# Node sums of a GNN kernel made by GpSimd in place of VectorE, and a buffer freed by its store's own semaphore

## Chip, cores and metric

One core of one Trainium2 chip. The metric is the device time of one execution in microseconds (us), median of several runs. The engines are TensorE (PE; its weight loads are shown as PEld), VectorE (DVE), ScalarE (ACT), GpSimd (POOL) and SyncE (SP), which here issues nearly all DMAs. SBUF is the memory on the chip, PSUM the accumulators that PE writes.

## What is computed

Three gated steps of a graph network on x (8 samples, 1024 nodes, 256 features), and a residual with layer norm:

```
h = x
for _ in range(3):
    a_in  = adj @ h ;  a_out = adj @ h            # both matrices are adj
    av = concat(a_in, a_out)
    z  = sigmoid(lin(av, w3) + lin(h, u3))
    r  = sigmoid(lin(av, w4) + lin(h, u3))
    hv = tanh(lin(av, w5) + lin(r * h, u5))
    h  = (1 - z) * h + z * hv
out = layernorm(x + h)
```

## The kernel before

**Precision.** Every float32 operand is kept as two halves, `hi` (rounded by ACT) and `lo` (the rest, a subtraction on DVE: whole minus `hi`), and every product is three matmuls, hi·hi, lo·hi and hi·lo, of 128x512 elements. In names below, a "split" is such a pair.

**Turns.** A turn is one step of one sample. Two samples of a pair take turns alternately, so there are 6 positions (`pos` 0 to 5) per pair and 24 turns, g = 0 to 23. Turn 0 stands by itself, turns 1 to 18 are three passes of a loop whose body is pos 1 to 5 of one pair and pos 0 of the next, turns 19 to 23 stand behind it. A turn is *fresh* where it has a new sample's x to prepare, at pos 0 and pos 5, and *final* where a sample has just been finished: pos 5, and pos 0 of all pairs but the first. I call pos 0 of the second to fourth pair (turns 6, 12 and 18) the boundaries.

**The product adj @ h** is a Strassen-Winograd scheme of 2 x 2 blocks. Its seven block products are `block_products` (line 601 on, the matmuls at line 504). They need four sums of blocks of the nodes, made in the turn before:

```
T1 = B12 - B11     T2 = B22 - T1     T4 = B21 - T2     T3 = B22 - B12
```

`sums_of_nodes` (line 1191) makes T1, T2 and T4 and `T3_sum` (line 1212) T3, all on DVE. They live in three buffers, `held_1` (T1), `held_2` (T2, then T3 once T2's low half is made) and `held_5` (T4). The same three buffers hold partial products P1, U2 and P5 in the next turn's first part, so T1 may be made once C11 is whole, T2 once C12 is whole, and T4 once the low half of C(1,1) is made. B.. are read from `x_in` in a fresh turn, else from `h_nodes`, which an exchange of 16 DMAs (line 364, from SP) fills.

**What PE does in a turn:** the seven block products, 84 matmuls; for each of the two column chunks c the gate R(c): 12 products with u3 (low and high halves of h), then 12 with w4, which wait for the splits C(c,0) and C(c,1) of the aggregate (line 642); then Z(0), V(0) of the aggregate, Z(1), V(1) of the aggregate, and V of r*h (line 660). In turn 0 the aggregate comes from `half_A` (line 528) and R has w4 before u3.

**What the other engines do around the change.** DVE, in `half()` (line 1164): block transposes of h, the updated h, `C11`, splits, `C22`; in a fresh turn `blocks_of_next_x` (line 1122), four transposes of `x_in` into the buffer `x_res`, for which it waits until `x_res` is free (line 1126); then `C12`, the split of h(1), and the low halves of C(1,1) (from held_5), C(0,1) and C(1,0) (from PSUM). After `half()` come the sums, the low halves of B11, T1 and T2, r*h of chunk 0, T3, the low halves of B21 and B22, r*h of chunk 1, and in a final turn the residual into `x_res`, its statistics and variances. ACT runs along with the high halves: `B11_hi`, `T1_T2_hi`, the gate r(0), `B21_B22_hi`, r(1), z(0) and so on (line 911 on). POOL only normalises the finished sample in place, in `x_res` (8 operations of 128x256, line 467), issues its store (line 471), waits for it to land, and clears a scrap tile, `large_home`, with a memset (line 474): that memset's semaphore, `s_res_free`, is what DVE and SP wait for before they write `x_res` again. All orders are written out by hand in each engine's program; each engine works through its own in order.

Of the kernel before, what the change touches and what calls it, by code (L numbers as in the profile page):

```python
# [45 lines left out]
ALU = mybir.AluOpType  # L46
# [17 lines left out]
def gnn_program(nc, x, adj, w3_w, w3_b, u3_w, u3_b, w4_w, w4_b, w5_w, w5_b, u5_w, u5_b, out):  # L64
# [12 lines left out]
    with ExitStack() as ctx:  # L77
# [3 lines left out]
        def sem(name):  # L81
            return ctx.enter_context(nc.semaphore(name))
# [65 lines left out]
        s_xres = sem("x_res_loaded")  # L148
        s_stored = sem("stored")
        s_end_stored = sem("last_rows_stored")  # L150
        s_res_free = sem("x_res_free")
        s_A11 = sem("A11_saved_or_loaded")
        s_A22 = sem("A22_saved_or_loaded")
        s_ident0 = sem("ident_zeroed")
# [189 lines left out]
        def _(sp):  # L344
# [10 lines left out]
            def load_x_res(n):  # L355
                sp.dma_start(x_res[:], nat(x, n)).then_inc(s_xres, DMA)
# [35 lines left out]
            def turn(p, pos, first=False, last=False):  # L392
                g = POS * p + pos
                i = pos % 2
                final, fresh, prepare = kind(pos, first, last)
                n = 2 * p - 1 if pos == 0 else 2 * p
                if not first:

                    sp.wait_ge(s_A22, DMA)
                    sp.wait_ge(s_P[1], g)  # L400
                    sp.dma_start(whole_home(STREAM), saved[1]).then_inc(s_A22, DMA)
                if last and pos == 1:

                    sp.wait_ge(s_op_lo["B22"], g)
                    for c in range(CHUNKS):
                        for h in range(2):
                            sp.dma_start(last_tiles(c, h), last_rows(x, c, h)).then_inc(s_xin, DMA)
                if not prepare:
                    sp.wait_ge(s_res_free, n + 1)
                    load_x_res(n)  # L410
                if final:
                    exchange_to_nodes(s_fblocks, n, s_fin)
                if fresh and prepare:
                    exchange_to_features(1 - i, x_res[:].rearrange("p (i k) d -> p i (k d)", i=Q), g + 1)
                elif not fresh:
                    exchange_to_nodes(s_blocks, g + 1, s_prep)
                if final and prepare:
                    sp.wait_ge(s_prep, EXCHANGE * (g + 2))
                    load_x_res(n)
                if prepare and not first:  # L420

                    sp.wait_ge(s_P[4], g)
                    sp.dma_start(whole_home(STREAM), saved[0]).then_inc(s_A11, DMA)
                if pos == 1 and not last:
                    sp.wait_ge(s_op_lo["B22"], g)
                    load_x_in(2 * p + 2)
                if pos == POS - 1 and not last:
                    sp.wait_ge(s_op_lo["B22"], g + 1)
                    load_x_in(2 * p + 3)

# [6 lines left out]
                for h in range(2 - c):  # L437
                    sp.dma_start(last_rows(out, c, h), last_tiles(c, h)).then_inc(s_end_stored, DMA)
            sp.wait_ge(s_end_stored, DMA * 2 * CHUNKS)
            sp.wait_ge(s_stored, DMA * (B - 1))  # L440


        @block.gpsimd
        def _(pool):
            nc.gpsimd.memset(ident[:], 0.0).then_inc(s_ident0, 1)
            nc.gpsimd.memset(minus_half[:], -0.5).then_inc(s_half, 1)
            pool.wait_ge(s_ident0, 1)
            nc.gpsimd.affine_select(out=ident[:], in_=ident[:], compare_op=ALU.not_equal, fill=1.0, base=0,
                                    pattern=[[-1, P]], channel_multiplier=1).then_inc(s_ident, 1)
            for i, b in enumerate((w3_b, u3_b, w4_b, w5_b, u5_b)):  # L450
                pool.dma_start(bias_row[i * DT:(i + 1) * DT, :], b.rearrange("(a p) -> a p", p=P)).then_inc(s_b, DMA)
            nc.gpsimd.memset(large_home[:], 0.0).then_inc(s_res_free, 1)
            pool.wait_ge(s_half, 1)

            def rows(m, ks):

                pool.wait_ge(s_var, m + 1)
                nc.gpsimd.tensor_tensor(rstd[:, ks], var_eps[:, ks], minus_half[:, ks], ALU.pow).then_inc(s_rstd, 1)  # L458
                pool.wait_ge(s_mean, m + 1)
                pool.wait_ge(s_rstd, m + 1)  # L460
                nc.gpsimd.tensor_tensor(shift[:, ks], minus_mean[:, ks], rstd[:, ks], ALU.mult).then_inc(s_shift, 1)

            def normalise_and_store(n):
                rows(n, slice(0, KT))
                pool.wait_ge(s_shift, n + 1)
                for k in range(KT):
                    row = nc.gpsimd.tensor_scalar(x_res[:, k, :], x_res[:, k, :], rstd[:, k:k + 1], shift[:, k:k + 1],  # L467
                                                  ALU.mult, ALU.add)
                row.then_inc(s_out, 1)
                pool.wait_ge(s_out, n + 1)  # L470
                pool.dma_start(out[n, :, :].rearrange("(k p) d -> p k d", p=P), x_res[:]).then_inc(s_stored, DMA)
                if n < B - 2:
                    pool.wait_ge(s_stored, DMA * (n + 1))
                    nc.gpsimd.memset(large_home[:], 0.0).then_inc(s_res_free, 1)

            for n in range(B - 1):
                normalise_and_store(n)
            rows(B - 1, slice(0, TAIL))
            for h in range(2):
                ks = slice(TAIL + 2 * h, TAIL + 2 * h + 2)  # L480
                pool.wait_ge(s_end_eps, h + 1)
                nc.gpsimd.tensor_tensor(rstd[:, ks], var_eps[:, ks], minus_half[:, ks], ALU.pow).then_inc(s_end_rstd, 1)
# [227 lines left out]
        def _(act):  # L710
# [50 lines left out]
            def turn(p, pos, first=False, last=False):  # L761
# [148 lines left out]
                    half()  # L910
                if prepare and not first:
                    B11_hi()
                    T1_T2_hi()
                r(0)
                if first:
                    S4_S1_hi()
                    r(1)
                    S2_hi_()
                    z(0)
                    rh_hi(0)  # L920
                    B11_hi()
                    B21_B22_hi()
                    T1_T2_hi()
                elif prepare:
                    B21_B22_hi()
                    r(1)
                    z(0)
                    rh_hi(0)
# [23 lines left out]
        def _(dve):  # L952
# [151 lines left out]
            def turn(p, pos, first=False, last=False):  # L1104
# [17 lines left out]
                def blocks_of_next_x():  # L1122

                    dve.wait_ge(s_xin, DMA * (2 * p + (2 if pos == 0 else 3)))
                    if not first:
                        dve.wait_ge(s_res_free, n + 1)
                    blocks = x_res[:].rearrange("p (i k) d -> p i (k d)", i=Q)
                    blocks_of_x(0, blocks)
                    blocks_of_x(1, blocks)
# [58 lines left out]
                    C_lo(0, 1, Y)  # L1188
                    C_lo(1, 0, X)

                def sums_of_nodes():

                    if fresh:
                        dve.wait_ge(s_xin, DMA * (2 * p + (2 if pos == 0 else 3)))
                    else:
                        dve.wait_ge(s_prep, EXCHANGE * (g + 2))
                    sub(by_feature(held_1), natural(0, 1, fresh), natural(0, 0, fresh)).then_inc(s_T["T1"], 1)
                    dve.wait_ge(s_T["T1"], g + 1)
                    sub(by_feature(held_2), natural(1, 1, fresh), by_feature(held_1)).then_inc(s_T["T2"], 1)
                    dve.wait_ge(s_T["T2"], g + 1)  # L1200
                    sub(by_feature(held_5), natural(1, 0, fresh), by_feature(held_2)).then_inc(s_T["T4"], 1)

                def node_operand_lo(m, whole):
                    dve.wait_ge(s_op_hi[m], g + 1)
                    lo(operand(m, 1), whole, operand(m, 0)).then_inc(s_op_lo[m], 1)

                def early_lo():
                    node_operand_lo("B11", natural(0, 0, fresh))
                    node_operand_lo("T1", by_feature(held_1))
                    node_operand_lo("T2", by_feature(held_2))  # L1210

                def T3_sum():
                    dve.wait_ge(s_op_lo["T2"], g + 1)
                    sub(by_feature(held_2), natural(1, 1, fresh), natural(0, 1, fresh)).then_inc(s_T["T3"], 1)

                def late_node_lo():
                    T3_sum()
                    node_operand_lo("B21", natural(1, 0, fresh))
                    node_operand_lo("B22", natural(1, 1, fresh))

# [10 lines left out]
                if first:  # L1231
# [1 line left out]
                    blocks_of_next_x()  # L1233
                    rh(0)
                    S4_lo()
                    sums_of_nodes()
                    rh(1)
                    S1_lo_()
                    rh_lo(0)
# [4 lines left out]
                    S2_lo_()  # L1244
                    node_operand_lo("T1", by_feature(held_1))
                    node_operand_lo("B22", natural(1, 1, fresh))
                    T3_sum()
                    update(g, i, 0)
                    return
                half()  # L1250
                if prepare:
                    sums_of_nodes()
                    early_lo()
                    rh(0)
                    late_node_lo()
                    rh(1)
                    if final:
                        residual(n)
# [64 lines left out]
```

## Time and profile before

| | |
|---|---|
| median of 3 runs | 1156.34 us (1155.36 to 1157.14) |
| the profiled execution, its own time | 1157.18 us |
| its span in the profile | 1155.4 us |
| granted PE clock over the span | 0.996 |
| PE busy | 1134.5 us (98%) |
| DVE busy | 777.5 us (67%) |
| ACT busy | 504.9 us (44%) |
| POOL busy | 73.0 us (6%) |
| mean DMA rate | 141 GB/s |

Times in the rows count from the span's start. A row of the time line has start, duration, engine, line of the kernel, operation, out<-in by the names of the buffers, shape, count, and in brackets the engine's idle time just before it with what ended it. Matmuls overlap in PE's pipeline: each is shown with 0.39 us, but they start 0.23 us apart.

### The profile page before, as it was taken

The numbers are of one execution on the slowest core, as the hardware profiler recorded it, in microseconds if no ns is written. First come the engines' busy times: TensorE is split into PE (matmuls) and PEld (weight loads), VectorE is DVE, ScalarE is ACT, GpSimd is POOL, SyncE is SP. The second block draws the span as 40 slices with busy tenths as digits, with TensorE's granted clock in tenths as the row PEclk, the third lists the DMA queues.
The fourth block names the chain that finished last, engine by engine and source line by source line (L and its number), as shares of the span: only waits on it lengthen the run. The fifth ranks groups of instructions, "written<-read, shape, count | busy, mean of one in ns | idle before, by whom it ended". The sixth has DMA issues, their size and how long they took to land.

```text
span 1155.4 us, 14016 instructions
## 1 busy us (share of the span) xinstructions
PE 1134.5 (98%) x5145; PEld 943.1 (82%) x5145; DVE 777.5 (67%) x1026; ACT 504.9 (44%) x807; POOL 73.0 (6%) x100
## 2 busy tenths in 40 slices
PE   9999999999999999999999999999999999999995
PEld 8988888888887888888877888888887888888884
DVE  6984755657777566575787655755777747556576
ACT  6654444444444444444434444444443444444432
POOL 1000000000303000000032000000020300000004
PEclk9999999999999999999999999999999999999998
DMA  9543524416746243263654732623456645144142
GB/s 295 200 120 115 182 67 116 115 68 187 241 155 200 94 144 110 73 183 95 196 166 131 251 110 73 182 72 111 128 167 196 220 128 182 61 123 111 72 146 74
DMA packets 95116, 163.44 MB, mean 141 GB/s; under 512 B 9542, under 2 KB 27472, under 8 KB 95056
## 3 DMA queue, kind: packets, MB, share of 16 engines
q1 hardware_dynamic: 92720, 154.96, 43.7%
q0 software_dynamic: 2064, 7.35, 1.7%
q8 instruction: 46, 0.75, 0.3%
q10 hardware_dynamic: 272, 0.26, 0.1%
q14 instruction: 14, 0.11, 0.0%
HBM read 117.45 MB, written 12.58 MB: 113 GB/s over the span
## 4 chain that ended last, share of the span: by engine, by line
PE 88%; DVE 4%; DMA 3%; POOL 2%; issue 1%; ACT 1%; SPq 0%; POOLq 0%; DVEq 0%; ACTq 0%
PE slot L494 45%; PE slot L504 32%; PE slot L660 9%; DMA out_dram<-x_res 3%; PE slot L528 2%; POOL x_res L467 2%; DMA h_nodes<-in_adj_dram 1%; DVE node_tiles L954 1%; DVE x_res L975 1%; DVE agg L954 0%; POOL rstd L458 0%; PE slot L544 0%; DVE x_in L957 0%; ACT agg L712 0%; DVE rbuf L1035 0%
## 5 line engine op out<-in xcount | busy, mean ns | idle before, releaser
L504 PE MATMUL slot<-adj_ops,node_tiles 128*128 128x512 f32 x1380 | 320.7, 389 | 2.8 <-ACT rbuf L803 2.4
L504 PEld LDWEIGHTS slot<-adj_ops,node_tiles 128*128 128x128 f32 x1380 | 258.8, 188 | 57.7 <-issue 3.2
L954 DVE TENSOR_TENSOR agg<-rbuf,agg 128x512 fp32r<-128x512 f32 x92 | 59.5, 688 | 131.4 <-ACT agg L712 131.3
L504 PE MATMUL slot<-adj_sums,node_tiles 128*128 128x512 f32 x552 | 128.9, 389 | 0.0
L494 PE MATMUL slot<-agg,w4T_hi 128*128 128x512 f32 x384 | 126.3, 390 | 2.2 <-DVE agg L954 2.2
L494 PE MATMUL slot<-node_tiles,u3T_hi 128*128 128x512 f32 x384 | 126.0, 389 | 0.0
L494 PE MATMUL slot<-agg,w5T_hi 128*128 128x512 f32 x384 | 126.0, 389 | 0.0
L494 PE MATMUL slot<-agg,dzT_hi 128*128 128x512 f32 x384 | 126.0, 389 | 0.0
L504 PEld LDWEIGHTS slot<-adj_sums,node_tiles 128*128 128x128 f32 x552 | 103.6, 188 | 21.5
L660 PE MATMUL slot<-agg,u5T_hi 128*128 128x512 f32 x368 | 117.0, 389 | 0.0
L1223 DVE TENSOR_TENSOR rbuf<-rbuf,hT 128x1024 f32<-128x1024 f32 x48 | 58.7, 1224 | 75.5 <-ACT rbuf L782 75.3
L803 ACT ACTIVATE rbuf<-slot,bias 128x512 f32<-128x512 f32 x96 | 61.1, 686 | 74.7 <-PE slot L660 68.1
L782 ACT ACTIVATE rbuf<-slot,bias 128x512 f32<-128x512 f32 x96 | 60.8, 686 | 72.7 <-PE slot L494 72.0
L789 ACT ACTIVATE slot<-slot,bias 128x512 f32<-128x512 f32 x96 | 59.4, 657 | 67.1 <-PE slot L494 67.1
L712 ACT ACTIVATE node_tiles<-held 128x512 fp32r<-128x512 f32 x92 | 55.9, 627 | 71.8 <-PE slot L504 36.9
L494 PEld LDWEIGHTS slot<-agg,w4T_hi 128*128 128x128 f32 x384 | 72.1, 188 | 18.2 <-issue 3.4
L960 DVE TENSOR_TENSOR rbuf<-rbuf,hT 128x1024 f32<-128x1024 f32 (+1 forms) x48 | 58.0, 1207 | 39.8 <-ACT rbuf L803 39.8
L494 PEld LDWEIGHTS slot<-node_tiles,u3T_hi 128*128 128x128 f32 x384 | 72.1, 188 | 15.0
L494 PEld LDWEIGHTS slot<-agg,dzT_hi 128*128 128x128 f32 x384 | 72.1, 188 | 14.9
L494 PEld LDWEIGHTS slot<-agg,w5T_hi 128*128 128x128 f32 x384 | 72.1, 188 | 14.9
L712 ACT ACTIVATE held<-slot 128x512 f32<-128x512 f32 x69 | 41.3, 599 | 97.3 <-PE slot L504 82.7
L712 ACT ACTIVATE agg<-rbuf 128x512 fp32r<-128x512 f32 x92 | 53.1, 624 | 68.9 <-PE slot L494 68.9
(122 smaller groups left out, 1607.6 us busy)
## 6 DMA issues: line engine op xcount, KB each, us to landing
adj_ops<-saved_A SPq DMA_DIRECT2D x45, 2048.0 KB, 10.2
h_nodes<-rbuf SPq DMA_DIRECT2D x368, 64.0 KB, 5.3
x_in<-in_x_dram SPq DMA_DIRECT2D x7, 1024.0 KB, 10.7
hT<-x_res SPq DMA_DIRECT2D x112, 64.0 KB, 2.0
x_res<-in_x_dram SPq DMA_DIRECT2D x7, 1024.0 KB, 5.7
out_dram<-x_res POOLq DMA_DIRECT2D x7, 1024.0 KB, 10.1
saved_A<-adj_ops SPq DMA_DIRECT2D x2, 2048.0 KB, 14.7
weight_rows<-in_L_gnn_w_w_dram SPq DMA_DIRECT2D x3, 512.0 KB, 11.9
```

Source lines behind the costliest of these rows:

```text
L467: row = nc.gpsimd.tensor_scalar(x_res[:, k, :], x_res[:, k, :], rstd[:, k:k + 1], shift[:, k:k + 1], ALU.mult, ALU.add)
L494: last = nc.tensor.matmul(ps[:, a, :], s, m, start=opens and n == 0, stop=closes and n == len(todo) - 1, skip_group_check=continues)
L504: last = nc.tensor.matmul(ps, node[:, low, cols], mov[:, k, :], start=not adds and k == n == 0, stop=k == KC - 1 and n == 2, skip_group_ch ...
L528: last = nc.tensor.matmul(cols(slot[c][:, a, :]), node[:, s], cols(mov[:, m]), start=(k == 0 and n == 0), stop=(k == KT - 1 and n == 2))
L660: last_ = nc.tensor.matmul(ps[:, a, :], s["u5"][:, k, a * P:(a + 1) * P], agg[:, c, low, k, :], start=False, stop=k == DT - 1 and n == 2)
L712: return nc.scalar.activation(dst, src, ACT.Copy)
L782: gate = nc.scalar.activation(gates(c)[:, a, :], slot[2 + c][:, a, :], ACT.Sigmoid, bias=bias[:, 1, a:a + 1])
L789: gate = nc.scalar.activation(slot[2 + c][:, a, :], slot[2 + c][:, a, :], ACT.Sigmoid, bias=bias[:, 0, a:a + 1])
L803: return nc.scalar.activation(gates(c)[:, a, :], slot[c][:, a, :], ACT.Tanh, bias=bias[:, 2, a:a + 1])
L954: return nc.vector.tensor_tensor(dst, src, hi.bitcast(F32), ALU.subtract)
L960: return nc.vector.tensor_tensor(dst, one, other, ALU.subtract)
L1223: nc.vector.tensor_tensor(like_h(gates(c)), like_h(gates(c)), chunk(i, c), ALU.mult).then_inc(s_rh, 1)
```

## The change

All four sums move from DVE's program into POOL's, in the order T1, T2, T4, T3, with the waits that DVE's order gave for nothing (C11, C12, the low half of C(1,1), and T2's low half). POOL goes through all turns; the normalising and storing of a sample stands behind the sums of the turn it belongs to. The semaphore `s_res_free` and the memsets go: who writes `x_res` waits for the semaphore of the store's DMA, which a small DMA into `large_home` counts up once at the start. ACT splits T1 and T2 behind r(0) instead of ahead of it, except in turn 0, where nothing moves on ACT. DVE makes the low halves of T1, T2, B21 and B22 in one go behind r*h of chunk 0. Since POOL now reads `x_in` and `h_nodes` on its own, SP waits for T3 before it overwrites them.

```diff
@@ sync
                 if last and pos == 1:
+                    sp.wait_ge(s_T["T3"], g)
                     sp.wait_ge(s_op_lo["B22"], g)
...
                 if not prepare:
-                    sp.wait_ge(s_res_free, n + 1)
+                    sp.wait_ge(s_stored, DMA * (n + 1))
                     load_x_res(n)
+                if not first:
+                    sp.wait_ge(s_T["T3"], g)
                 if final:
                     exchange_to_nodes(s_fblocks, n, s_fin)
...
                 if pos == 1 and not last:
+                    sp.wait_ge(s_T["T3"], g)
                     sp.wait_ge(s_op_lo["B22"], g)
                     load_x_in(2 * p + 2)
                 if pos == POS - 1 and not last:
+                    sp.wait_ge(s_T["T3"], g + 1)
                     sp.wait_ge(s_op_lo["B22"], g + 1)
                     load_x_in(2 * p + 3)
...
-            sp.wait_ge(s_stored, DMA * (B - 1))
+            sp.wait_ge(s_stored, DMA * B)
@@ gpsimd
-            nc.gpsimd.memset(large_home[:], 0.0).then_inc(s_res_free, 1)
+            pool.dma_start(large_home[0:DT, 0:KT], w3_b.rearrange("(a p) -> a p", p=P)[:, 0:KT]).then_inc(s_stored, DMA)
...
                 pool.dma_start(out[n, :, :].rearrange("(k p) d -> p k d", p=P), x_res[:]).then_inc(s_stored, DMA)
-                if n < B - 2:
-                    pool.wait_ge(s_stored, DMA * (n + 1))
-                    nc.gpsimd.memset(large_home[:], 0.0).then_inc(s_res_free, 1)
-
-            for n in range(B - 1):
-                normalise_and_store(n)
+
+            def sums_of_nodes(g, fresh):
+
+                if g == 0:
+                    pool.wait_ge(s_w_lo, 3)
+                    pool.wait_ge(s_bias_in, 1)
+                else:
+                    pool.wait_ge(s_C11, g)
+                if fresh:
+                    pool.wait_ge(s_xin, DMA * (2 * (g // POS) + (2 if g % POS == 0 else 3)))
+                else:
+                    pool.wait_ge(s_prep, EXCHANGE * (g + 2))
+                sub(by_feature(held_1), natural(0, 1, fresh), natural(0, 0, fresh)).then_inc(s_T["T1"], 1)
+                pool.wait_ge(s_T["T1"], g + 1)
+                if g:
+                    pool.wait_ge(s_C12, g)
+                sub(by_feature(held_2), natural(1, 1, fresh), by_feature(held_1)).then_inc(s_T["T2"], 1)
+                pool.wait_ge(s_T["T2"], g + 1)
+                if g:
+                    pool.wait_ge(s_C_lo[1][1], g + 1)
+                sub(by_feature(held_5), natural(1, 0, fresh), by_feature(held_2)).then_inc(s_T["T4"], 1)
+                pool.wait_ge(s_T["T4"], g + 1)
+                pool.wait_ge(s_op_lo["T2"], g + 1)
+                sub(by_feature(held_2), natural(1, 1, fresh), natural(0, 1, fresh)).then_inc(s_T["T3"], 1)
+
+            for g in range(POS * PAIRS):
+                p, pos = divmod(g, POS)
+                if g < POS * PAIRS - 1:
+                    sums_of_nodes(g, pos in (0, POS - 1))
+                if g and pos in (0, POS - 1):
+                    normalise_and_store(2 * p - 1 if pos == 0 else 2 * p)
@@ scalar
                 if prepare and not first:
                     B11_hi()
-                    T1_T2_hi()
                 r(0)
...
                 elif prepare:
+                    T1_T2_hi()
                     B21_B22_hi()
@@ vector
                     if not first:
-                        dve.wait_ge(s_res_free, n + 1)
+                        dve.wait_ge(s_stored, DMA * (n + 1))
...
+                def B11_lo():
                     node_operand_lo("B11", natural(0, 0, fresh))
+
+                def other_lo():
                     node_operand_lo("T1", by_feature(held_1))
                     node_operand_lo("T2", by_feature(held_2))
...
                     node_operand_lo("B21", natural(1, 0, fresh))
                     node_operand_lo("B22", natural(1, 1, fresh))
...
                     S4_lo()
-                    sums_of_nodes()
                     rh(1)
...
                     node_operand_lo("B22", natural(1, 1, fresh))
-                    T3_sum()
                     update(g, i, 0)
                     return
                 half()
                 if prepare:
-                    sums_of_nodes()
-                    early_lo()
+                    B11_lo()
                     rh(0)
-                    late_node_lo()
+                    other_lo()
                     rh(1)
```

## Rows read from the trace of the kernel before

**Rows 1.** The page's first part: busy time, share of the span and instructions.
```profile
PE 1134.5 (98%) x5145; PEld 943.1 (82%) x5145; DVE 777.5 (67%) x1026; ACT 504.9 (44%) x807; POOL 73.0 (6%) x100
```

**Rows 2.** The waits of PE, whole span: us in total, times, longest.
```profile
PE slot L504 <- ACT rbuf L803: 2.4, 2, 1.3
PE slot L494 <- DVE agg L954: 2.2, 3, 0.9
...
PE slot L504 <- ACT held L712: 0.4, 1, 0.4
```

**Rows 3.** The chain that ended last, at the first boundary: start, us, what.
```profile
308.48 9.81 DMA out_dram<-x_res
318.35 0.16 POOL large_home L474
...
318.61 0.16 DVE x_res L975
```

**Rows 4.** The time line of DVE behind the transposes, first boundary.
```profile
321.02 0.67 DVE L957 TENSOR_TENSOR slot<-held,slot 128x512 f32<-128x512 f32 x1
321.60 1.21 DVE L954 TENSOR_TENSOR node_tiles<-hT,node_tiles 128x1024 fp32r<-128x1024 f32 x1
322.72 0.68 DVE L954 TENSOR_TENSOR agg<-held,agg 128x512 fp32r<-128x512 f32 x1
323.32 0.69 DVE L954 TENSOR_TENSOR agg<-slot,agg 128x512 fp32r<-128x512 f32 x1
```

**Rows 5.** The time line of PE, first and third boundary.
```profile
324.15 0.47 PE L494 MATMUL slot<-agg,w4T_hi 128*128 128x512 f32 x1 [0.47 <-DVE agg L954]
...
884.26 0.47 PE L494 MATMUL slot<-agg,w4T_hi 128*128 128x512 f32 x1 [0.87 <-DVE agg L954]
```

**Rows 6.** Groups by line and engine: busy us, mean ns | idle before.
```profile
L960 DVE TENSOR_TENSOR held<-h_nodes 128x512 f32<-128x512 f32 x32 | 21.9, 684 | 3.5 <-DMA h_nodes<-rbuf 3.5
...
L712 ACT ACTIVATE node_tiles<-held 128x512 fp32r<-128x512 f32 x92 | 55.9, 627 | 71.8 <-PE slot L504 36.9 <-PE slot L494 28.8 <-DVE held L960 5.9
```

**Rows 7.** The time line of DVE, and one row of PE, first turn.
```profile
38.93 2.29 DVE L960 TENSOR_TENSOR adjT<-adjT 128x2048 f32<-128x2048 f32 x1
41.25 2.29 DVE L960 TENSOR_TENSOR adjT<-adjT 128x2048 f32<-128x2048 f32 x1
43.88 1.23 DVE L954 TENSOR_TENSOR node_tiles<-hT,node_tiles 128x1024 fp32r<-128x1024 f32 x1 [0.34 <-ACT node_tiles L712]
45.34 0.40 PE L494 MATMUL slot<-node_tiles,u3T_hi 128*128 128x512 f32 x1
...
70.57 0.68 DVE L960 TENSOR_TENSOR held<-x_in 128x512 f32<-128x512 f32 x1
```

**Rows 8.** The time line of POOL and DVE while POOL normalises, two stretches.
```profile
301.86 1.22 DVE L1035 TENSOR_TENSOR rbuf<-rbuf,slot 128x1024 f32<-128x1024 f32 x1
303.01 0.56 POOL L467 TENSOR_SCALAR x_res<-x_res,rstd,shift 128x256 f32<-128x256 f32 x1
303.12 1.52 DVE L957 TENSOR_TENSOR hT<-hT,rbuf 128x1024 f32<-128x1024 f32 x1
303.55 1.52 POOL L467 TENSOR_SCALAR x_res<-x_res,rstd,shift 128x256 f32<-128x256 f32 x1
...
1132.87 1.07 POOL L467 TENSOR_SCALAR x_res<-x_res,rstd,shift 128x256 f32<-128x256 f32 x1
1132.98 0.69 DVE L957 TENSOR_TENSOR h_nodes<-hT,rbuf 128x512 f32<-128x512 f32 x1
1133.59 0.89 DVE L960 TENSOR_TENSOR rbuf<-rbuf,hT 128x512 f32<-128x512 f32 x1
```

**Rows 9.** The time line of DVE, PE and ACT in turn 9, an ordinary one.
```profile
461.46 0.68 DVE L954 TENSOR_TENSOR agg<-slot,agg 128x512 fp32r<-128x512 f32 x1
464.36 0.39 PE L494 MATMUL slot<-agg,w4T_hi 128*128 128x512 f32 x1
467.27 1.27 ACT L782 ACTIVATE rbuf<-slot,bias 128x512 f32<-128x512 f32 x2 [1.56 <-PE slot L494]
```

More of the change, by code:

```diff
@@ L150, in gnn_program @@
         s_end_stored = sem("last_rows_stored")
-        s_res_free = sem("x_res_free")
         s_A11 = sem("A11_saved_or_loaded")
@@ L451, in _, with sub @@
                 pool.dma_start(bias_row[i * DT:(i + 1) * DT, :], b.rearrange("(a p) -> a p", p=P)).then_inc(s_b, DMA)
-            nc.gpsimd.memset(large_home[:], 0.0).then_inc(s_res_free, 1)
+            pool.dma_start(large_home[0:DT, 0:KT], w3_b.rearrange("(a p) -> a p", p=P)[:, 0:KT]).then_inc(s_stored, DMA)
             pool.wait_ge(s_half, 1)
+            def sub(dst, one, other):
+                return nc.gpsimd.tensor_tensor(dst, one, other, ALU.subtract)
             def rows(m, ks):
@@ L1189, in half @@
                     C_lo(1, 0, X)
[L1191 to L1201, printed above, removed]
                 def node_operand_lo(m, whole):
@@ L1205, in node_operand_lo @@
                     lo(operand(m, 1), whole, operand(m, 0)).then_inc(s_op_lo[m], 1)
-                def early_lo():
+                def B11_lo():
                     node_operand_lo("B11", natural(0, 0, fresh))
+                def other_lo():
                     node_operand_lo("T1", by_feature(held_1))
                     node_operand_lo("T2", by_feature(held_2))
[L1212 to L1216, printed above, removed]
-                    T3_sum()
                     node_operand_lo("B21", natural(1, 0, fresh))
@@ L1246, in turn @@
                     node_operand_lo("B22", natural(1, 1, fresh))
-                    T3_sum()
                     update(g, i, 0)
```

## The prediction, made before the change was run

> **What bounds the kernel now.** I read the page's first part, then the list of waits of TensorE (PE), then the places in the time line where those waits stand. PE is busy 1134.5 us of the 1155.4 us span [rows 1]; the rest is 20.9 us. Five of them are waits of PE at six places among the turns [rows 2], the other 16 lie at the two ends, which the change does not enter. The six: three times for a split by VectorE (DVE) in the first turn of a new pair of samples, 2.2 us; twice 2.4 us in all at the loop's back edge, where the releaser shown had long been done; once 0.4 us for a held product in the turn after the first. GpSimd (POOL) and the 777.5 us of DVE work are far from a bound. So an engine relieved of work is worth nothing by itself: only what is on the way to one of these waits counts. The back edge stays, since the change takes nothing from PE. What the change can win at most is 2.2 + 0.4 = 2.6 us, 0.22% of the time. I call 0.2%, 2.3 us, what a measurement of this kernel can tell from no change.
>
> At the boundary of pairs the chain is: store of x_res lands at 318.29, POOL wakes, clears a scrap tile (0.16) and only that releases DVE at 318.61 [rows 3]. DVE then does four transposes, the sum C12, the split of h, the split of C(1,1), and the split of C(0,1), which ends at 324.01 [rows 4]; PE, which waits for just this one, goes on at 324.15 after 0.47 us idle, and after 0.87 at the third boundary [rows 5].
>
> **Part 1, x_res freed by the store.** Between landing and first transpose lie 0.32 us [rows 3]: a hop of 0.06 to POOL, 0.16 of memset, 0.10 of hop to DVE. One hop stays, so the gap becomes 0.06 to 0.16; I take 0.07, a gain of 0.25 us at each of the three boundaries, wholly on the path: **-0.75**. It can't be more than 0.32 each. The small DMA that takes the place of the first memset has its first waiter only in turn 5: nothing.
>
> **Part 2, 92 sums leave DVE.** A sum takes DVE 0.68 us [rows 6], so a turn is relieved of some 2.7 us, but in the turns with a loop DVE waits afterwards for the r gate anyway, and nothing ahead of PE's wait is removed: nothing, in 22 of 23 turns. In the first turn T3 stands ahead of the chain that ends in PE's 0.4 us wait; its removal starts the rest 0.60 earlier (0.68 less the 0.08 by which DVE's operations overlap; 70.57 in [rows 7]).
>
> **Part 3, the same sums on POOL.** No row shows such a sum there. What the rows show is how POOL and DVE share their way to SBUF [rows 8]. POOL's rows of x_res, 256 elements of one input, follow each other at 0.54 us when alone. A DVE operation with both inputs in SBUF (hT and rbuf) that arrives during a row takes 1.52 us; the same shape with one input in PSUM takes 1.22 beside such rows. So DVE waited 0.30 us. The row behind it took 1.52 instead of 0.54: it waited until DVE was through. And at 1132.98 DVE has two such operations one right behind the other while a POOL row waits: the first takes 0.69, the second, of the same size, 0.89. The waiting row was let in **between** them, and DVE paid 0.20. The Trainium skill ("SBUF — State Buffer", Who interferes with whom) says that a DVE instruction with two SBUF inputs and a GpSimd instruction that reads SBUF exclude each other for the whole of an instruction; the rows agree, and add the order in which a waiter is served.
>
> How long a sum holds DVE back: it reads 2 x 512 elements where a row reads 256, four times as many, so 4 x 0.20 = 0.8 to 4 x 0.30 = 1.2 us. I take 1.0. Low end 0.4, if the two inputs are read at once (2 x 0.20); high end 2.2, if the whole spacing counts (4 x 0.54). As the next DVE operation starts some 0.08 us before the one ahead of it ends, DVE loses 0.92. By the Trainium skill ("GPSIMD Engine Reference", section 3.1), two-input work costs about 2.6 cycles per element at 1.2 GHz, an estimate of 1.1 us for 512 elements; with that the sum below would end 0.7 us higher.
>
> Now where the sums fall. **Boundary turns** (three). T1 may start when C11 is whole, long before the store lands, and meets DVE time to spare. T2 waits for C12, which ends at 321.69; POOL asks some 0.2 us later (a hop of 0.06 [rows 3], and 0.11 until a row reads: the one that began at 303.01 held DVE up at 303.12 [rows 8]), when the split of h (both inputs in SBUF, 321.60 to 322.81) already runs, and waits behind it [rows 4]. Behind it DVE has the split of C(1,1), also both inputs in SBUF, and then the one PE waits for. As at 1133.59, T2 is let in first: C(0,1) comes 0.92 later. Less the 0.25 of part 1 that is +0.67 each: **+2.0** in all, and PE's three waits grow to about 1.1, 1.5 and 1.5 us.
>
> **First turn.** POOL's T1 may start when the weights' low halves and the biases are ready, just before DVE begins two dependent subtractions of 2.29 us each and then the split of h(0) [rows 7]. T1 is let in between the two, T2 between the second and the split: 2 x 0.92 = 1.84. In hand are the 0.34 that DVE idles before the split and the 0.08 by which its end, 45.11, beats PE's next group at 45.34 with a hop of 0.15: 0.42. So PE waits +1.4 there. T3 later falls between the splits of S2 and T1: +0.92 - 0.60 = **+0.3** at PE's 0.4 us wait. Together **+1.7**. What PE loses here is not caught up, since the chain of this turn hangs on PE's own end.
>
> **All other turns.** T1 waits for the exchange, which lands about when the split of h(1) runs. Even if T1 and T2 both get ahead of the splits, 2 x 0.92 = 1.84, DVE's last needed split ends at 462.14 where PE wants it at 464.36, less a hop of 0.15: 2.07 in hand [rows 9]. Nothing; past 1.1 us per sum this cover is gone in the turns where both get in. T1 and T2 are split by ACT only behind r(0), from 468.54 [rows 9], some 7 us after that split: two sums of even 2.2 us fit. T4 and T3 are needed only in the next turn's block products.
>
> **Part 4, the splits behind r(0).** ACT's r(0) starts when PE's R(0) ends, after 1.56 us of idling [rows 9], so the splits ahead of it cost it nothing. Behind it they must leave r(1) alone: R(1) is 24 products after R(0), where 12 take 2.8 us (464.36 to 467.2), so r(1) can start 5.6 us after r(0), and r(0) with four splits takes 1.27 + 4 x 0.63 = 3.8 [rows 6, 9]. Nothing; were PE's R(1) not there, r(1) would slip by the two splits, 1.3 us.
>
> **SP's queue.** The new waits for T3 stand ahead of the exchange and of loads of x_in. The exchange's T3 is that of the turn before, made in the middle of it. The loads of x_in wait about one sum longer and are read first in the next fresh turn. On POOL, the rows and the store stand behind T3 of their own turn, which needs only the split of T2; they wait for the variances at the end of that turn. Nothing, in either direction; were a load late, ACT's first split of the next fresh turn would wait.
>
> Sum: boundaries 3 x (0.92 - 0.25) + first turn (1.84 - 0.42) + (0.92 - 0.60) = 2.0 + 1.4 + 0.3 = **+3.7 us**; with x lost each time it is 6x - 1.77. The profiled execution took 1157.18, span 1155.4, so it would become 1160.9; it lies 0.84 above the median of the three runs, 1156.34, to which I apply the sum: **1160.0**.
>
> **Rivals.** (A) *Shared access does not reach the path*: DVE's back-to-back operations keep POOL out until one with a PSUM input comes, and the subtractions of the first turn do the same. For it: the evidence for being let in is one pair of rows at the end of the kernel. Against it: those two rows, and the 0.30 at 303.12. Then -0.75 and up to -0.4 from T3's removal, less what T1 costs between two dependent subtractions (0.92 - 0.42 = 0.5): -0.65, **1155.7**, within 0.2%. It decides where less than 0.3 us is lost each time, the zero of 6x - 1.77. (B) *POOL's sum is as slow as its spacing says*, 2.2 us: 2.12 lost each time, boundaries 3 x 1.87 = 5.6, first turn 4.24 - 0.42 + 1.5 = 5.3, and one sum per ordinary turn just eats the 2.07: **+11, 1167**. For it: patterns in pieces of 32 elements, of which no row on POOL tells. (C) *The waits vanish*: everything on the way is shortened, POOL's sums cost no one anything, and the boundary chain loses more than its 0.32 us: at most -2.6, **1153.8**. Against it: the wait is 0.87 long and the edit touches 0.32 of it.
>
> **How the numbers follow.** Forecast 0.55, A 0.31, B 0.09, C 0.05. The forecast's own range runs from 0.6 us per sum (0.52 lost, +1.3) to 1.45 (1.37 lost, +6.5): 1157.6 to 1162.8. The range of all, 8 in 10, reaches down to A's and up past the forecast: 1155.3 to 1163.8. Slower by over 2.3 us: the forecast where over 0.68 is lost (0.49) and B, 0.58. Within: the rest of the forecast, A and a fifth of C, 0.38. Faster: 0.04.
>
> **What would show it.** Right: PE's waits for the C split at the three boundaries over 1 us each, with a POOL sum (T2) between the split of h and the split of C(1,1); a PE wait of over 1 us near 45 us; the gap from the store's landing to the transpose under 0.16. Wrong: those waits shorter than 0.5, T2 drawn only behind C(0,1), POOL sums spaced over 2 us, or PE waits in ordinary turns.

## The result, and the profile after

The changed kernel takes 1161.9 us (1160.12 to 1163.15, 4 runs), the kernel before beside it 1155.98; the ratio is 1.0048, interval 1.0035 to 1.006. So it is 5.6 us slower, 4.0 to 6.9. Run again with five runs against 21 of the kernel before it gave 1.0043, 1.003 to 1.0057.

The page's first part and PE's waits in the changed kernel, which answer to [rows 1] and [rows 2] (us in total, times, longest):

```profile
span 1158.3 us, 14106 instructions
PE 1134.4 (98%) x5145; PEld 942.6 (81%) x5145; DVE 770.1 (66%) x934; ACT 501.3 (43%) x807; POOL 229.9 (20%) x186
```

```profile
PE slot L526 <- DVE agg L986: 4.8, 3, 1.7
...
PE slot L536 <- ACT rbuf L835: 1.7, 2, 0.9
...
PE slot L526 <- DVE node_tiles L986: 1.3, 1, 1.3
PE slot L536 <- ACT held L744: 0.9, 1, 0.9
```

PE's work has not changed, and DVE is relieved of 92 operations but of only 7.4 us: a sum took it 0.68 us, some 63 us in all, and most of that has come back as longer operations. The waits that the change can reach grew from 2.2 + 0.4 = 2.6 us to 4.8 + 1.3 + 0.9 = 7.0: 4.4 us. The profiled executions differ by less, 2.9 us of span, because two other things fell in its favour: the loop's back edge took 1.7 us instead of 2.4, and the opening part, loads of adj and x, ended 0.9 us sooner (R(0) of the first turn begins at 41.67 instead of 42.58). In a second profile of the changed kernel R(0) begins at 42.57, so the opening is scatter; the back edge took 1.4 there, and whether the change has a part in that is open.

The first boundary on DVE, POOL and PE, in order of time, answers to [rows 3 to 5]:

```profile
319.79 2.49 DVE L1007 STREAM_TRANSPOSE x_res<-x_in 128x512 f32<-128x512 f32 x4 [2.38 <-DMA out_dram<-x_res]
322.20 0.67 DVE L989 TENSOR_TENSOR slot<-held,slot 128x512 f32<-128x512 f32 x1
322.78 1.20 DVE L986 TENSOR_TENSOR node_tiles<-hT,node_tiles 128x1024 fp32r<-128x1024 f32 x1
323.01 2.12 POOL L460 TENSOR_TENSOR held<-x_in,held 128x512 f32<-128x512 f32 x1 [7.98 <-DVE slot L989]
323.90 1.77 DVE L986 TENSOR_TENSOR agg<-held,agg 128x512 fp32r<-128x512 f32 x1
325.60 0.68 DVE L986 TENSOR_TENSOR agg<-slot,agg 128x512 fp32r<-128x512 f32 x1
326.43 0.47 PE L526 MATMUL slot<-agg,w4T_hi 128*128 128x512 f32 x1 [1.59 <-DVE agg L986]
...
606.89 0.47 PE L526 MATMUL slot<-agg,w4T_hi 128*128 128x512 f32 x1 [1.67 <-DVE agg L986]
...
887.23 0.47 PE L526 MATMUL slot<-agg,w4T_hi 128*128 128x512 f32 x1 [1.51 <-DVE agg L986]
```

T2 on POOL starts when C12 is made and waits behind the split of h(1). It ends at 325.13; the split of C(1,1), which stands right behind that of h(1), takes 1.77 us instead of 0.68. Of the same length, 128x512, the split of C(0,1) has an input in PSUM and takes 0.68 as ever, though POOL's T4 begins beside it at 325.82. PE waits for it 1.59 us.

The first turn on DVE, POOL and PE answers to [rows 7]:

```profile
38.01 2.29 DVE L992 TENSOR_TENSOR adjT<-adjT 128x2048 f32<-128x2048 f32 x1
38.02 3.42 POOL L460 TENSOR_TENSOR held<-x_in 128x512 f32<-128x512 f32 x1 [32.99 <-DVE u5T_lo L986]
40.33 3.26 DVE L992 TENSOR_TENSOR adjT<-adjT 128x2048 f32<-128x2048 f32 x1
41.52 3.22 POOL L460 TENSOR_TENSOR held<-x_in,held 128x512 f32<-128x512 f32 x1
43.52 2.31 DVE L986 TENSOR_TENSOR node_tiles<-hT,node_tiles 128x1024 fp32r<-128x1024 f32 x1
45.89 0.50 PE L526 MATMUL slot<-node_tiles,u3T_hi 128*128 128x512 f32 x1 [1.31 <-DVE node_tiles L986]
...
68.03 3.20 POOL L460 TENSOR_TENSOR held<-x_in 128x512 f32<-128x512 f32 x1 [21.04 <-DVE node_tiles L986]
70.00 1.78 DVE L986 TENSOR_TENSOR node_tiles<-held,node_tiles 128x512 fp32r<-128x512 f32 x1
```

T1 waits behind the first subtraction and is let in ahead of the second (3.26 instead of 2.29), T2 ahead of the split of h(0) (2.31 instead of 1.23), T3 ahead of the split of T1 (1.78 instead of 0.69). A POOL row's duration here holds its wait: the sum that shows 3.42 us began 0.01 behind a DVE operation of 2.29.

### The profile page after: what moved, and what is told of

The parts are those of the page before. It is cut to its first block, busy times and chain, and to the rows that moved or that the text cites. A ratio compares the mean times of both kernels' runs of the same rounds, so it can differ in the third digit from the quotient of the medians.

```text
span 1158.3 us, 14106 instructions
## 1 busy us (share of the span) xinstructions
PE 1134.4 (98%) x5145; PEld 942.6 (81%) x5145; DVE 770.1 (66%) x934; ACT 501.3 (43%) x807; POOL 229.9 (20%) x186
## 4 chain that ended last, share of the span: by engine, by line
PE 87%; DVE 5%; DMA 3%; POOL 2%; issue 1%; ACT 1%; SPq 0%; POOLq 0%; DVEq 0%; ACTq 0%
PE slot L526 44%; PE slot L536 32%; PE slot L692 9%; DMA out_dram<-x_res 3%; POOL x_res L474 2%; PE slot L560 2%; DVE node_tiles L986 1%; DVE agg L986 1%; DMA h_nodes<-in_adj_dram 1%; DVE x_res L1007 0%; DVE adjT L992 0%; POOL rstd L465 0%; PE slot L576 0%; ACT agg L744 0%; DVE x_in L989 0%
## 5 line engine op out<-in xcount | busy, mean ns | idle before, releaser
L460 POOL TENSOR_TENSOR held<-h_nodes 128x512 f32<-128x512 f32 x32 | 52.7, 1646 | 547.5 <-DMA h_nodes<-rbuf 430.9
```

The costliest lines, as they stand in the source:

```text
L460: return nc.gpsimd.tensor_tensor(dst, one, other, ALU.subtract)
```

## The experiments

Theory S is the forecast's: a sum costs time only where it is let in between two DVE operations that lie on the way to a wait of PE, and there it costs about 1.1 us. The rivals: L, the handing over of x_res got slower; W, POOL's work costs time wherever it stands; H, POOL holds DVE off for all that it has queued.

**x_res freed by the store, alone.** The kernel before with this part only:

```diff
-                if n < B - 2:
-                    pool.wait_ge(s_stored, DMA * (n + 1))
-                    nc.gpsimd.memset(large_home[:], 0.0).then_inc(s_res_free, 1)
...
-                    sp.wait_ge(s_res_free, n + 1)
+                    sp.wait_ge(s_stored, DMA * (n + 1))
...
-                        dve.wait_ge(s_res_free, n + 1)
+                        dve.wait_ge(s_stored, DMA * (n + 1))
```

> The kernel before, with x_res freed by the store's own semaphore and nothing else changed; all sums stay on VectorE. Theory S (GpSimd's sums cost time only where one is let in between two VectorE operations on the way to a wait of TensorE, about 1.1 us each; the store part gains 0.25 to 0.3 us per boundary): TensorE's three boundary waits shrink from 0.47, 0.85 and 0.87 to about 0.2, 0.6 and 0.6 us, time 0.8 us below the kernel before. Rival L (the handing over of x_res is itself what got slower in the changed kernel): boundary waits of 1.5 us and a time over 2 us above the kernel before.

Measured: ratio 0.9991 (0.9982 to 1.0), 1.0 us below the kernel before. PE's boundary waits in its profile:

```profile
PE slot L490 <- DVE agg L950: 1.5, 3, 0.8
```

1.5 us instead of 2.2, a gain of 0.7 where 0.75 was expected; singly they are 0.42, 0.81 and 0.23, not the 0.2, 0.6 and 0.6 expected. The chains that ended last tell why, this run's first, then the kernel before's second and third boundary, which answer to [rows 3]:

```profile
308.60 10.06 DMA out_dram<-x_res
...
587.79 10.46 DMA out_dram<-x_res
...
867.83 9.87 DMA out_dram<-x_res
```

```profile
588.04 10.19 DMA out_dram<-x_res
...
868.19 10.22 DMA out_dram<-x_res
```

The transposes begin at 318.69, 598.27 and 877.72, so the gap behind the landing is 0.02 or 0.03 us at all three boundaries instead of 0.31 or 0.32: 0.29 gained at each. The store itself took 0.25 and 0.27 us longer at the first two and 0.35 less at the third. The two together give waits of 0.43, 0.83 and 0.23, as found; that the sum comes so near the forecast is in part the luck of these stores. L falls.

**T2 late in fresh turns.** The changed kernel with

```diff
-                if g:
+                if g and fresh:
+                    pool.wait_ge(s_C_lo[0][1], g + 1)
+                elif g:
                     pool.wait_ge(s_C12, g)
```

> The changed kernel, in which GpSimd begins T2 of the fresh turns only when the low half of C(0,1) is made (instead of when C12 is made), so that it can't come between the splits of h and of C(1,1). Theory S: the split of C(1,1) at the boundaries takes 0.69 us again instead of 1.77, the boundary waits of TensorE fall from 1.59, 1.67 and 1.51 to about 0.2, 0.6 and 0.5 us, time 3.3 us below the changed kernel; the waits of 1.31 and 0.88 us in and behind the first turn stay. Rival W (the time comes from GpSimd's work in general, wherever it stands: 92 sums beside VectorE's work and the transfers): within 1 us of the changed kernel.

Measured: ratio 1.0008 (0.9999 to 1.0017). Against the changed kernel's 1.0043 to 1.0048 that is 4.0 to 4.6 us less, where 3.3 was expected. The first boundary, DVE and POOL:

```profile
323.44 1.20 DVE L988 TENSOR_TENSOR node_tiles<-hT,node_tiles 128x1024 fp32r<-128x1024 f32 x1
324.57 0.68 DVE L988 TENSOR_TENSOR agg<-held,agg 128x512 fp32r<-128x512 f32 x1
...
326.00 2.98 POOL L460 TENSOR_TENSOR held<-x_in,held 128x512 f32<-128x512 f32 x2 [10.51 <-DVE agg L988]
```

The split of C(1,1) is back at 0.68 and the boundary waits sum to 2.0 us instead of 4.8. They are 0.72, 0.56 and 0.77, more than the 0.2, 0.6 and 0.5 expected; the stores took 10.36, 10.20 and 10.41 us here. One wait on one semaphore, with POOL doing the same work, gives back most of the loss: W falls.

**All late.** The same, and in the first turn

```diff
                     pool.wait_ge(s_bias_in, 1)
+                    pool.wait_ge(s_h_lo, 2)
...
                 pool.wait_ge(s_op_lo["T2"], g + 1)
+                if g == 0:
+                    pool.wait_ge(s_diff, 1)
```

> As the run with T2 late in fresh turns, and in addition T1 of the first turn begins only behind the split of h(1), and T3 of the first turn only when VectorE has made candidate minus h of chunk 0, so that it stands beside a VectorE operation with an input in PSUM. Theory S: the waits of 1.31 us near 45 us and 0.88 us near 81 us go to 0 or nearly, the boundary waits are about 0.2, 0.6 and 0.5 us; time 5.5 us below the changed kernel, 0.5 to 1.2 us below the kernel before. Rival W: within 1 us of the changed kernel.

Measured: ratio 0.9988 (0.9979 to 0.9997), 1.4 us below the kernel before. The waits near 45 and 81 us are gone from its list; at the boundaries 1.5 us are left. T3 of the first turn now runs beside a DVE operation of the same time with one input in PSUM, and neither is longer for it:

```profile
71.74 1.22 DVE L1072 TENSOR_TENSOR rbuf<-rbuf,slot 128x1024 f32<-128x1024 f32 x1
71.80 1.30 POOL L460 TENSOR_TENSOR held<-x_in 128x512 f32<-128x512 f32 x1 [17.27 <-DVE rbuf L997]
```

All 92 sums are on POOL here, as in the changed kernel, and against the store part alone (0.9991) nothing that can be told apart has been won or lost. The waits are 5.5 us less than in the changed kernel, as expected; the measured ratios differ by 6.4 to 6.9 us.

**T2 in two halves.** The changed kernel with

```diff
+                if g and fresh:
+                    sub(by_feature(held_2)[:, 0:2], natural(1, 1, fresh)[:, 0:2], by_feature(held_1)[:, 0:2])
+                    sub(by_feature(held_2)[:, 2:4], natural(1, 1, fresh)[:, 2:4], by_feature(held_1)[:, 2:4]
+                        ).then_inc(s_T["T2"], 1)
```

> The changed kernel, with T2 of the fresh turns made as two instructions of 256 elements instead of one of 512. Theory S, by which VectorE waits for the one GpSimd instruction that is let in: only the first half comes between the splits of h and of C(1,1), the split of C(1,1) takes about 1.2 us (0.69 plus 0.55) instead of 1.77, the second half comes in beside the split of C(0,1), which has an input in PSUM; boundary waits about 1.0, 1.1 and 1.0 us, time 1.6 us below the changed kernel. Rival H (GpSimd holds VectorE off for all of its work that is queued): the split of C(1,1) takes 1.8 to 2.2 us, time as the changed kernel or up to 1 us above it.

Measured: ratio 1.0024 (1.0014 to 1.0034), 2.8 us above the kernel before, so some 2.2 to 2.8 below the changed one, where 1.6 was expected. DVE and POOL at the first boundary:

```profile
323.43 1.20 DVE L991 TENSOR_TENSOR node_tiles<-hT,node_tiles 128x1024 fp32r<-128x1024 f32 x1
323.66 1.57 POOL L460 TENSOR_TENSOR held<-x_in,held 128x256 f32<-128x256 f32 x1 [8.32 <-DVE slot L994]
324.55 1.23 DVE L991 TENSOR_TENSOR agg<-held,agg 128x512 fp32r<-128x512 f32 x1
325.19 1.18 POOL L460 TENSOR_TENSOR held<-x_in,held 128x256 f32<-128x256 f32 x1
```

1.23 where 1.2 was expected: 0.55 lost, half of 1.09. The second half needs nothing from the first, yet it did not come in ahead of the split of C(1,1), which would then have lost 1.1 us. DVE waits for one POOL instruction, and the price follows its length; H falls. The boundary waits, 1.41, 1.13 and 1.22, shrank by 0.2 to 0.5, less than the 0.5 to 0.6 expected: the stores took 10.48, 10.17 and 10.27 us here, 10.14, 10.22 and 10.05 in the changed kernel's profile.

**The changed kernel again.**

> The changed kernel itself once more, with more runs, as the measure for the others. Theory S: TensorE's waits sum to 4.4 us more than in the kernel before (1.3 and 0.9 in and behind the first turn, 1.5 to 1.7 at each boundary), so 4.4 us above the kernel before. If the time is 6 us above it again, some 1.5 us come from a place that the waits of TensorE inside the turns don't show.

Measured: 1.0043 (1.003 to 1.0057), 5.0 us. Its five waits sum to 7.1 us against 2.6: 4.5. The half microsecond between is inside the interval.

**C(0,1) first on DVE.** All late, but T2 again right behind C12, and in `half()`

```diff
-                    h_lo(1)
-                    C_lo(1, 1, held_5)
                     C_lo(0, 1, Y)
+                    h_lo(1)
+                    C_lo(1, 1, held_5)
                     C_lo(1, 0, X)
```

> The changed kernel with the first turn's T1 and T3 late as in the run with all late, T2 again right behind C12, but on VectorE the split of C(0,1) stands ahead of the splits of h(1) and C(1,1) in every turn. Theory S: T2 is let in while VectorE waits for ScalarE or works on C(0,1) with its input in PSUM, so TensorE's next group doesn't wait at the boundaries at all (0.1 us at most); time 1.3 to 2 us below the run with all late, 2.5 to 3 us below the kernel before. Rival W or one by which the order on VectorE doesn't matter: no faster than the run with all late.

Measured: ratio 0.9983 (0.9974 to 0.9992), 2.0 us below the kernel before and the fastest of all. DVE, POOL and PE at the first boundary:

```profile
320.61 0.66 DVE L992 TENSOR_TENSOR slot<-held,slot 128x512 f32<-128x512 f32 x1
321.42 1.29 POOL L460 TENSOR_TENSOR held<-x_in,held 128x512 f32<-128x512 f32 x1 [7.58 <-DVE slot L992]
321.94 0.69 DVE L989 TENSOR_TENSOR agg<-slot,agg 128x512 fp32r<-128x512 f32 x1 [0.67 <-ACT agg L747]
322.55 1.25 DVE L989 TENSOR_TENSOR node_tiles<-hT,node_tiles 128x1024 fp32r<-128x1024 f32 x1
323.48 0.39 PE L529 MATMUL slot<-agg,w4T_hi 128*128 128x512 f32 x1
```

T2 runs while DVE waits for ACT and then works from PSUM, in 1.29 us, and PE's row has no idle time in front of it. There is no wait of PE at any boundary in this profile. Against the run with all late the median ratio is lower by 0.0005, 0.6 us, where 1.3 to 2 were expected; the two intervals overlap, and its back edge took 3.2 us in the profile, where the other profiles have 1.3 to 2.5. Whether the new order on DVE has to do with that is open. No run has this order with the sums left on DVE, so it does not show that the move of the sums has any part in the gain.

**ACT's splits early again.** All late, with T1 and T2 split ahead of r(0):

```diff
                     B11_hi()
+                    T1_T2_hi()
                 r(0)
...
                 elif prepare:
-                    T1_T2_hi()
                     B21_B22_hi()
```

> The run with all late, with ScalarE's splits of T1 and T2 ahead of r(0) again, as in the kernel before. Prediction's part 4 (the move is worth nothing either way): within 0.5 us of the run with all late; ScalarE's r(0) starts later at the boundaries, by 1 to 2 us, and TensorE does not wait for it. Rival (with the sums on GpSimd, ScalarE waits for T2 in every turn and r(0) holds up TensorE): waits of TensorE at the products of Z, over 0.5 us each, time 3 us or more above.

Measured: 0.9991 (0.9982 to 1.0), against 0.9988 with the splits behind r(0). ACT at the first boundary:

```profile
322.51 0.63 ACT L749 ACTIVATE node_tiles<-held 128x512 fp32r<-128x512 f32 x1
324.71 0.63 ACT L749 ACTIVATE node_tiles<-held 128x512 fp32r<-128x512 f32 x1 [1.57 <-POOL held L460]
326.50 1.27 ACT L819 ACTIVATE rbuf<-slot,bias 128x512 f32<-128x512 f32 x2 [1.16 <-PE slot L531]
```

ACT waits 1.57 us for T2 and still 1.16 for PE before r(0), so r(0) is not even later, as I had expected it to be, and PE's list has no wait at the products of Z. No worth of the move can be told from nothing, either way.

**The waits and the times together.** PE's waits at the boundaries, near 45 us and near 81 us, summed from each profile and taken against the 2.6 us of the kernel before, beside the measured difference:

| run | waits, us | against before | measured, us (interval) |
|---|---|---|---|
| store part alone | 1.8 | -0.7 | -1.0 (-2.1 to 0.0) |
| changed kernel, again | 7.1 | +4.5 | +5.0 (+3.5 to +6.6) |
| T2 in halves | 5.9 | +3.4 | +2.8 (+1.6 to +3.9) |
| T2 late | 4.2 | +1.7 | +0.9 (-0.1 to +2.0) |
| all late | 1.5 | -1.1 | -1.4 (-2.4 to -0.3) |
| splits early | 1.4 | -1.2 | -1.0 (-2.1 to 0.0) |
| C(0,1) first | 0.0 | -2.6 | -2.0 (-3.0 to -0.9) |

Each sum lies inside its interval. For the first comparison of the changed kernel (+5.6, 4.0 to 6.9) it does too, though 1.2 us of that are not in the waits of its profile; no run tells whether they are more than scatter.

A wait that is new or gone weighs some 0.16 us more than its row says, since idle time is counted from the end of a matmul shown with 0.39 us while the next could start 0.23 behind its start. That changes only the last line much: four waits are gone there, so -3.2, just outside the interval, and its longer back edge gives 0.7 of it back.

What scatters in the waits themselves is the store: in the profiles of the kernel before and of all runs that keep DVE's order it takes 9.80 to 10.53 us at a boundary. In these seven runs, both of the changed kernel among them, each of the three boundary waits is that of the kernel before, less 0.29 for the gap, plus what the store took longer, plus 1.09 us for a whole T2 let in, 0.55 for a half or nothing for a late one, within 0.05 us.

## Why the prediction was right

**Sign and mechanism.** Slower, by POOL sums let in ahead of DVE operations on the way to PE's waits: all five places were named, and each wait grew there, those at the boundaries over 1 us each, as was named for a sign. PE waits in no ordinary turn. 3.7 us were forecast, 4.4 stand in the waits, 5.0 and 5.6 were measured.

**The mis-sized term** is how long a sum holds DVE back, "I take 1.0", so 0.92 lost. The rows say 1.09 lost: 1.77 for 0.68, 1.78 for 0.69, 2.31 for 1.23; only the second subtraction lost 0.97. With 6x - 1.77 that gives 4.8. Its upper estimate, four times the 0.30 that DVE lost behind a row [rows 8], is 1.2 or 1.12 after the overlap, the better one. The estimate of 1.1 us worked out with the Trainium skill ("GPSIMD Engine Reference", section 3.1) comes near as well: less the same overlap of 0.08 it is 1.03 lost.

**Part 1.** -0.75 forecast; the gap shrank by 0.29 at each boundary, 0.87 in all, and the waits by 0.7 in the run with this part alone, whose stores took longer. The chain that ended last in the changed kernel, first boundary, answers to [rows 3]:

```profile
309.62 10.14 DMA out_dram<-x_res
319.76 0.02 issue
319.79 0.04 DVE x_res L1007
```

The transpose follows the landing by 0.03 us, not the 0.07 assumed: 0.29 gained there.

**First boundary**: +0.67 forecast, +1.12 found. The 1.09 lost less 0.29 gained give 0.80; the rest is the store, which took 10.14 us to land in this execution and 9.81 in that of [rows 3]. At the other two, 1.67 after 0.85 and 1.51 after 0.87, the growth is 0.82 and 0.64, with stores of 10.22 after 10.19 and 10.05 after 10.22.

**First turn**: 1.4 forecast near 45 us. PE's R(0) begins, in the kernel before and in the changed one, with

```profile
42.58 0.40 PE L494 MATMUL slot<-agg,w4T_hi 128*128 128x512 f32 x1
```

```profile
41.67 0.40 PE L526 MATMUL slot<-agg,w4T_hi 128*128 128x512 f32 x1
```

The group with u3 starts 2.76 us behind that before (45.34 in [rows 7]) and 4.22 after (45.89): 1.46 lost, of which the row shows 1.31. That it comes so near the 1.4 is luck in part. 0.97 + 1.08 less the 0.42 in hand would be 1.63; there was 0.17 more in hand, since the hop from DVE to PE was 0.06 (45.83 to 45.89) where 0.15 was assumed, and the split, which no longer follows an idle time, starts 0.07 before the subtraction ahead of it ends. Near 81 us +0.3 forecast, +0.5 found: 1.09 for a sum less 0.60.

**Ordinary turns.** "Nothing" was right, and for the reason given. Groups by line on DVE in the changed kernel, the splits of C(1,1) (busy us, mean ns):

```profile
L986 DVE TENSOR_TENSOR agg<-held,agg 128x512 fp32r<-128x512 f32 x23 | 35.4, 1541 | 0.0
```

Before, their mean was 685 ns. 18 of the 23 take 1.77 or 1.78; only the three at the boundaries cost PE anything. In turn 9 the 2.07 us in hand [rows 9] cover it, and PE's row has no idle time:

```profile
462.84 1.78 DVE L986 TENSOR_TENSOR agg<-held,agg 128x512 fp32r<-128x512 f32 x1
...
466.34 0.39 PE L526 MATMUL slot<-agg,w4T_hi 128*128 128x512 f32 x1
```

**Parts 2 and 4** were put at nothing. The run with all late has both, and beyond the first turn's T3 nothing can be told apart from the store part alone; the run with the splits early undoes part 4 and its ratio stays within 0.4 us, with intervals of 1 us to either side.

**Rival A** fell: operations on DVE one right behind the other do let POOL in. **Rival B** fell: a sum that no DVE operation holds up takes 1.28 to 1.3 us, not 2.2. **Rival C**'s -2.6 us were thought out of reach for this change, and were: the run with C(0,1) first needed another order on DVE to come to -2.0.

## What to carry to other kernels

Before work is moved to GpSimd to relieve VectorE, look for pairs of VectorE operations with both inputs in SBUF on the way to the bounding engine's wait: a GpSimd instruction that reads SBUF can be let in between them, as in 18 of 23 turns here, and VectorE pays most of its length, here 1.09 us for 512 elements of two inputs, more than the 0.68 that it saves. The cure is placing, not less work: let the GpSimd instruction wait for a moment when VectorE waits itself or reads from PSUM, cut it shorter, or put the VectorE operation that is awaited ahead of the pair. Here the relief of VectorE, which is not the bound, won nothing that can be told from zero: with all sums late the kernel is as fast as with the store part alone. So look first whether the relief meets a wait at all.

## What the runs showed of the hardware beyond that

DVE loses by the length of the one POOL instruction in front of it: 1.09 us for 128x512 and 0.55 for 128x256, both with two inputs; other lengths of two inputs were not tried. And in the places read here one waiter was served at a time, in turn, on both sides: T1 was let in between two subtractions of DVE and T2 behind the second, and the second half of T2 let the split of C(1,1) pass ahead of it (1.23 us, only one half lost).
